# A recommender tower: two samples per product pass, pairs taken as a ring, and one-hot compares shared out anew

### What is the reference?

```python
e = jnp.stack([tbl_f[ids[:, f]] for f in range(27)], axis=1)     # 512 x 27 x 128
dot = jnp.einsum('bnd,bmd->bnm', e, e)
z = dot.reshape(512, 27 * 27)[:, [i * 27 + j for j in range(1, 27) for i in range(j)]]   # 351 pairs
h = jnp.concatenate([z, dense_ctx], axis=1)                      # 351 + 16 = 367 columns
h = jnp.maximum(h @ W_top1 + b_top1, 0.0)                        # 512 wide
h = jnp.maximum(h @ W_top2 + b_top2, 0.0)                        # 256 wide
y = h @ W_top3                                                   # 1 wide
```

### What was edited?

Compares: VectorE makes seven of the eight mask blocks and ScalarE one. Of VectorE's seven, three are still one `tensor_tensor`, whose second operand lies in PSUM, and four are `tensor_scalar` operations of one block each. There are four table buffers in place of five. VectorE copies only groups from the tenth on that have an odd number; ScalarE copies the others.

Order: nine groups stand among the whole-table steps and none directly before the first fill; before, ten stood there and two more before the first fill.

Products: a pass takes two samples as both operands, 64 by 54 columns, and all of a chunk's products lie in one PSUM tile of four banks. Of the four blocks of a pass the two on the diagonal are used. VectorE transposes straight out of PSUM, once for each of the two samples, appends the first 13 slots once more behind the 27, and the pairs are read as a ring: slot i with the slots i+1 to i+13 (modulo 27). Two engines copy two quadrants of 32 partitions each. The weights are reordered on the host, the dense values come in transposed, and the tiles are copied out by one operation.

```diff
 ORDER = (
-    "wwgwwgwwgwwgwwgwwgwwgwwgwwgwwgwwwwgg"
-    "ffffpgffTf1fpg2fTf31gffp2T31gffffp2T3123"
+    "wwgwwgwwwwgwwgwwgwwwwgwwgwwwwgwwg"
+    "ffffpgffffpT1g2gffffpT31g2g3ggffffpT12T3123"
 )
...
-    TABLEBUFS = 5
+    TABLEBUFS = 4
...
-    ACT_BLOCKS = 2
+    ACT_BLOCKS = 1
+    JOINT = 3
     DVE_BLOCKS = BLOCKS - ACT_BLOCKS
...
-        rows_t = sb("rows_t", [P, CHUNKS, P, NF])
+        rows_t = sb("rows_t", [P, CHUNKS, P, QUAD])
...
+        prod_ps = psum("prod_ps", [P, NQ, 2 * QUAD])
...
+        flipped = table_sb[:].rearrange("p k w -> p (k w)")[:, 0:PAIR * TURNS * QUAD].rearrange("p (h w) -> p h w", h=PAIR)
+
+        def ring(q):
+
+            buffer = flipped[QUAD * q:QUAD * (q + 1), q % PAIR, :]
+            return bass.AP(buffer.tensor, buffer.offset + QUAD,
+                           [buffer.ap[0], [QUAD + 1, NF], [QUAD, STEPS_ROUND]])
...
         def dve_turns(n):
 
-            return turns[n][0] == "group" and (turns[n][1] % 2 == 1 if n < LAST_WHOLE else (len(turns) - n) % 2 == 1)
+            return turns[n][0] == "group" and turns[n][1] >= 9 and turns[n][1] % 2 == 1
...
-                bank_free(pe, "fill", x)
+                    wait(pe, flips_done, PAIR * c)
+                    if c == 0:
+                        pe.wait_ge(margins_zero, 1)
                 for k in range(FILLG):
                     m = FILLG * f + k
-                    for s in range(SQ):
-                        sample = rows_t[:, c, SQ * m + s, :]
-                        last = nc.tensor.matmul(fill_bank(x)[QUAD * s:QUAD * s + NF - 1, k, 1:NF],
-                                                sample[:, 0:NF - 1], sample[:, 1:NF], start=True, stop=True)
+                    for g in range(SQ // PAIR):
+                        first = SQ * m + PAIR * g
+                        two = rows_t[:, c, first:first + PAIR, :]
+                        last = nc.tensor.matmul(prod_ps[PAIR * QUAD * g:PAIR * QUAD * (g + 1), m, 0:PAIR * NF],
+                                                two.rearrange("d s i -> d (s i)"), two[:, :, 0:NF],
+                                                start=True, stop=True)
                 last.then_inc(filled, 1)
...
             def pack(c):
-                dve.wait_ge(dve_fill, FILLS // 2 * (c + 1))
-                dve.wait_ge(act_fill, FILLS // 2 * (c + 1))
...
-                flip(c, 1, SPLIT_J, NF)
-                flip(c, 0, 1, SPLIT_J)
-                dve.wait_ge(flipped, 2 * c + 2)
-                for place in DVE_PLACES:
-                    last = copy_pairs(nc.vector.tensor_copy, c, 0, *place)
+
+                dve.wait_ge(filled, FILLS * (c + 1))
...
+                for h in range(PAIR):
+                    nc.vector.transpose(flipped[:, h, 0:NF * QUAD],
+                                        prod_ps[:, :, NF * h:NF * (h + 1)].rearrange("p m j -> p j m")
+                                        ).then_inc(flips_done, 1)
+                dve.wait_ge(flips_done, PAIR * (c + 1))
+                nc.vector.tensor_copy(flipped[:, :, NF * QUAD:TURNS * QUAD], flipped[:, :, 0:STEPS_ROUND * QUAD]
+                                      ).then_inc(rounds_closed, 1)
+                dve.wait_ge(rounds_closed, c + 1)
+
+                wait(dve, tiled, c - 1)
+                for q in DVE_QUADS:
+                    last = copy_ring(nc.vector.tensor_copy, c, q)
                 last.then_inc(dve_packed, 1)
...
             def onehots(k, h):
                 dve.wait_ge(ids_wide_in[k], 16)
 
-                blocks = HALVES[h][:-1]
-                shape = [TP, len(blocks), B]
-                nc.vector.tensor_tensor(onehot[:, k % PARTBUFS, blocks[0]:blocks[-1] + 1, :],
-                                        ids_wide[:, k % TABLEBUFS, :].unsqueeze(1).to_broadcast(shape),
-                                        row_ps[:, blocks[0]:blocks[-1] + 1].unsqueeze(2).to_broadcast(shape),
-                                        ALU.is_equal).then_inc(dve_onehot, 1)
+                if h == 0:
+                    shape = [TP, JOINT, B]
+                    nc.vector.tensor_tensor(onehot[:, k % PARTBUFS, 0:JOINT, :],
+                                            ids_wide[:, k % TABLEBUFS, :].unsqueeze(1).to_broadcast(shape),
+                                            row_ps[:, 0:JOINT].unsqueeze(2).to_broadcast(shape), ALU.is_equal)
+                for b in HALVES[h]:
+                    if JOINT <= b < DVE_BLOCKS:
+                        last = nc.vector.tensor_scalar(onehot[:, k % PARTBUFS, b, :], ids_wide[:, k % TABLEBUFS, :],
+                                                       row_no[:, b:b + 1], None, ALU.is_equal)
+                last.then_inc(dve_onehot, 1)
```

More of the change, by code:

```diff
@@ L45, in slot_order, with ring_places @@
     return sorted(small) + [f for f in range(len(row_counts)) if f not in small]
[L48 to L54, removed]
+def ring_places(n_slots, n_dense):
+    steps, tiles = n_slots // 2, 3
+    firsts = n_slots // tiles
+    dense = [(k * n_dense // tiles, (k + 1) * n_dense // tiles) for k in range(tiles)]
+    return steps, firsts, dense
 def dlrm_tower_kernel(nc, dense, ids, ids_whole, tables, w1, b1, w2, b2, w3, out):
@@ L62, in dlrm_tower_kernel @@
     NG = NF - WHOLE
-    B, NDENSE = dense.shape
+    NDENSE, B = dense.shape
     H1, H2 = w2.shape
@@ L85, in dlrm_tower_kernel @@
     assert all(t.shape[0] == TROWS for t in tables[:WHOLE]) and P * BLOCKS == TROWS
-    PLACES, NPACKED = pair_places(NF, NDENSE)
-    KT = -(-NPACKED // P)
-    KSIZE = [min(P, NPACKED - k * P) for k in range(KT)]
+    STEPS_ROUND, FIRSTS, DENSE = ring_places(NF, NDENSE)
+    KT = len(DENSE)
+    PAIRS = FIRSTS * STEPS_ROUND
+    KSIZE = [PAIRS + hi - lo for lo, hi in DENSE]
+    TURNS = NF + STEPS_ROUND
+    PAIR = 2
+    assert FIRSTS * KT == NF and max(KSIZE) <= P
+    DVE_QUADS, ACT_QUADS = (2, 3), (0, 1)
     HALF = T1 // 2
     assert HALF == T2 == 2 and NF <= QUAD and NF % 2 == 1
-    ACT_BLOCKS = 2
+    ACT_BLOCKS = 1
+    JOINT = 3
     DVE_BLOCKS = BLOCKS - ACT_BLOCKS
-    HALVES = [list(range(h * DVE_BLOCKS // 2, (h + 1) * DVE_BLOCKS // 2)) + [DVE_BLOCKS + h] for h in range(2)]
-    assert ACT_BLOCKS == 2 and DVE_BLOCKS % 2 == 0
+    HALVES = [list(range(h * BLOCKS // 2, (h + 1) * BLOCKS // 2)) for h in range(2)]
+    assert BLOCKS % 2 == 0 and ACT_BLOCKS < BLOCKS // 2
     plan = []
@@ L106, in dlrm_tower_kernel @@
     turns = [(step, x[0] if step == "whole" else x) for step, x in plan
-             if step == "group" or step == "whole" and x[1] == 1]
+             if step in ("group", "tiles") or step == "whole" and x[1] == 1]
     def groups_of(c):
@@ L115, in dlrm_tower_kernel @@
     bank_at = [n % (WIDE_BANKS if n <= LAST_WHOLE else 2) for n in range(len(turns))]
-    fills = [(step, x) for step, x in plan if step in ("fill", "tiles")]
-    fill_at = {t: n for n, t in enumerate(fills)}
     with ExitStack() as ctx:
@@ L141, in dlrm_tower_kernel @@
         onehot = sb("onehot", [TP, PARTBUFS, BLOCKS, B], F32R)
-        prods = sb("prods", [P, NF, NQ])
-        packed = sb("packed", [P, CHUNKS, NPACKED])
-        packed_t = sb("packed_t", [P, KT, P])
+        packed = sb("packed", [P, 2, KT * PAIRS])
+        packed_t = sb("packed_t", [P, KT, B])
         w1_sb = sb("w1_sb", [P, KT, H1])
@@ L154, in dlrm_tower_kernel @@
         turned_ps = [psum(f"turned_ps{i}", [P, TG, P]) for i in range(2)]
[L156 to L161, removed]
-        mlp_ps = [psum("mlp_ps_dve", [P, 4, P]), psum("mlp_ps_act", [P, 4, P])]
-        row_ps = prod_ps[0][:, 3, 0:BLOCKS]
-        def flip_ps(c, i):
-            return (mlp_ps if c == 0 else flipped_ps)[i][:].rearrange("p a b -> p (a b)")
+        prod_ps = psum("prod_ps", [P, NQ, 2 * QUAD])
+        turn_banks = turned_ps + [prod_ps[:, NQ // 4 * i:NQ // 4 * (i + 1), :].rearrange("p (a t) j -> p a (t j)", t=2)
+                                  for i in range(WIDE_BANKS - 2)]
+        mlp_ps = [psum("mlp_ps_dve", [P, 4, P]), psum("mlp_ps_act", [P, 4, P])]
+        row_ps = mlp_ps[0][:, 3, 0:BLOCKS]
+        flipped = table_sb[:].rearrange("p k w -> p (k w)")[:, 0:PAIR * TURNS * QUAD].rearrange("p (h w) -> p h w", h=PAIR)
[3 more added lines that the diff above has]
+                           [buffer.ap[0], [QUAD + 1, NF], [QUAD, STEPS_ROUND]])
         def mlp_bank(c, i):
@@ L193, in dlrm_tower_kernel @@
         minus_row_no_ready = sem("minus_row_no_ready")
-        prod_ps_zero = sem("prod_ps_zero")
+        margins_zero = sem("margins_zero")
         gathered = [sem(f"gathered_c{c}_s{first}") for c, first, _ in GROUPS]
@@ L206, in dlrm_tower_kernel @@
         filled = sem("filled")
-        dve_fill = sem("dve_fill")
-        act_fill = sem("act_fill")
-        flipped = sem("flipped")
+        tiled = sem("tiled")
+        flips_done = sem("flips_done")
+        rounds_closed = sem("rounds_closed")
         dve_packed = sem("dve_packed")
@@ L221, in dlrm_tower_kernel @@
         y_out = sem("y_out")
-        LAYER_IN = 16 * 6
```

(108 more changed lines are left out.)

### What does the profiler show before the change?

How to read it: one execution, slowest core, us unless ns; L and a number is a source line. 1 busy time by engine, 2 the same in 40 slices (tenths; PEclk the granted TensorE clock), 3 DMA queues, 4 the chain that set the end, 5 groups by cost and what they waited for, 6 DMA issues and landing times.

```text
span 116.5 us, 3428 instructions
## 1 busy us (share of the span) xinstructions
PE 92.1 (79%) x1464; PEld 75.7 (65%) x1464; DVE 74.3 (64%) x99; ACT 71.2 (61%) x134; POOL 62.4 (54%) x67
## 2 busy tenths in 40 slices
PE   0029999995997689999999667499979879738892
PEld 0026788883865568888788445399959748637870
DVE  3199999999999999999992133312822442316310
ACT  5199799999999999999931513603432351205120
POOL 3777777767777777877776776776300000000000
PEclk9999999999999999999999999859999999999999
DMA  1889999699988461112111221222100000000000
GB/s 49 261 333 391 388 379 362 203 398 339 374 246 268 140 250 45 45 45 68 45 49 46 56 65 51 56 62 51 45 6 6 0 0 6 6 0 6 0 0 1
DMA packets 7425, 14.96 MB, mean 128 GB/s; under 512 B 2482, under 2 KB 2994, under 8 KB 7411
## 3 DMA queue, kind: packets, MB, share of 16 engines
q1 hardware_dynamic: 5490, 10.82, 26.8%
q0 software_dynamic: 1920, 3.94, 11.6%
HBM read 14.75 MB, written 0.00 MB: 127 GB/s over the span
## 4 chain that ended last, share of the span: by engine, by line
POOL 40%; PE 26%; issue 19%; DVE 6%; DMA 4%; ACT 3%; DVEq 0%; ACTq 0%
POOL rows L307 40%; PE prod_ps L360 10%; PE mlp_ps_dve L386 5%; PE mlp_ps_act L386 3%; DVE flipped_ps L448 3%; PE turned_ps L386 3%; DMA rows<-in_tbl,ids_sb 2%; ACT prods L421 2%; PE turned_ps L347 2%; DMA ids_sb<-in_ids 2%; PE turned_ps L398 1%; DVE packed L426 1%; DVE prods L421 1%; PE prod_ps L371 1%; PE mlp_ps_dve L406 1%
## 5 line engine op out<-in xcount | busy, mean ns | idle before, releaser
L307 POOL DMA_INDIRECT rows<-in_tbl,ids_sb x60 | 61.7, 1028 | 19.2 <-issue 18.0
L506 DVE TENSOR_TENSOR onehot<-ids_wide,prod_ps 128x1536 fp32r<-128x1536 int32 x24 | 40.9, 1745 | 3.2 <-DMA ids_wide<-in_ids_whole 3.2
L334 PE MATMUL turned_ps<-onehot,table_hi 128*128 128x512 f32 x56 | 17.3, 435 | 8.0 <-ACT table_hi L557 8.0
L360 PE MATMUL prod_ps<-rows_t 128*26 128x26 f32 x1024 | 12.7, 193 | 7.0 <-issue 6.0
L566 ACT ACTIVATE distance<-ids_wide,minus_row_no 128x512 f32<-128x512 int32 x24 | 16.1, 726 | 3.3 <-DMA ids_wide<-in_ids_whole 3.2
L334 PEld LDWEIGHTS turned_ps<-onehot,table_hi 128*128 128x128 f32 x56 | 11.1, 208 | 10.1 <-issue 7.9
L360 PEld LDWEIGHTS prod_ps<-rows_t 128*26 128x26 f32 x1024 | 10.7, 105 | 9.6 <-issue 7.7
L334 PE MATMUL turned_ps<-onehot,table_lo 128*128 128x512 f32 x56 | 16.1, 411 | 0.0
L498 DVE TENSOR_TENSOR table_lo<-table_sb,table_hi 128x1024 fp32r<-128x1024 f32 x12 | 14.5, 1214 | 0.0
L557 ACT CAST table_hi<-table_sb 128x1024 fp32r<-128x1024 f32 x12 | 12.8, 1070 | 0.6 <-DMA table_sb<-in_tbl 0.6
L334 PEld LDWEIGHTS turned_ps<-onehot,table_lo 128*128 128x128 f32 x56 | 11.1, 200 | 3.2 <-DVE table_lo L498 0.8
(11 more groups left out here) (52 smaller groups left out, 95.4 us busy)
## 6 DMA issues: line engine op xcount, KB each, us to landing
table_sb<-in_tbl SPq DMA_DIRECT2D x12, 512.0 KB, 6.9
ids_wide<-in_ids_whole SPq DMA_DIRECT2D x12, 256.0 KB, 5.8
rows<-in_tbl,ids_sb POOLq DMA_INDIRECT x60, 3.7
w_sb<-in_w SPq DMA_DIRECT2D x1, 768.0 KB, 7.8
w_sb<-in_w SPq DMA_DIRECT2D x1, 512.0 KB, 7.8
packed<-in_dense SPq DMA_DIRECT2D x1, 32.0 KB, 7.1
ids_sb<-in_ids SPq DMA_DIRECT2D x1, 30.0 KB, 1.8
w_sb<-in_w SPq DMA_DIRECT2D x1, 1.0 KB, 7.6
```

What stands on the lines that cost most here:

```text
L307: nc.gpsimd.indirect_dma_start(out=rows[:, c % ROWBUFS, slot - WHOLE, :], out_offset=None, in_=tables[slot][:, :], in_offset=bass.Indirect ...
L334: last = nc.tensor.matmul(ps[:].rearrange("d a b -> d (a b)")[:, 0:B], part[:, k % PARTBUFS, b * P:(b + 1) * P], onehot[:, k % PARTBUFS, b ...
L360: last = nc.tensor.matmul(fill_bank(x)[QUAD * s:QUAD * s + NF - 1, k, 1:NF], sample[:, 0:NF - 1], sample[:, 1:NF], start=True, stop=True)
L506: nc.vector.tensor_tensor(onehot[:, k % PARTBUFS, blocks[0]:blocks[-1] + 1, :], ids_wide[:, k % TABLEBUFS, :].unsqueeze(1).to_broadcast(sh ...
```

### How long did it take before?

| what | value |
|---|---|
| median of 3 runs | 118.36 us (118.18 to 121.07) |
| the profiled execution's own time | 118.39 us |
| span of its trace | 116.5 us |
| PE busy | 92.1 us (79%) |
| PEld busy | 75.7 us (65%) |
| DVE busy | 74.3 us (64%) |
| ACT busy | 71.2 us (61%) |
| POOL busy | 62.4 us (54%) |
| mean granted TensorE clock | 0.984 |

### Faster or slower?

Run time went up by 11.9%.

The changed kernel takes 132.51 us (median of 4 runs, 131.97 to 133.67) against 118.62 us for the kernel before, a ratio of 1.119 with a 95% interval of 1.109 to 1.128. It is slower, and the time lies outside the forecast range. The span of the trace grew from 116.5 to 131.2 us.

What follows compares the result with a forecast made beforehand. VectorE was taken to set the pace until about 64 us, then TensorE. Sum: 118.4 - 6 (product stage) - 1.5 (fewer groups) - 1 (chain behind) + 2 (gathers held up), about 112.0 us, range 107.0 to 117.5.

Steps and rivals of the forecast that it cites:

- Behind the products with the tables the chain is TensorE's, and the halts between banks disappear, net 1 us: After the table products: halts of 0.73 and 2.04 us and bank copies vanish, longer transposes count against it; net gain 1 us.
- A one-block compare costs 0.35 us: VectorE's mask compares: 0.35 us per block, estimated between 0.29 and 0.58 us, giving 52 us for twelve tables.
- the product stage gains 6 us: Table products: VectorE's work falls from 56.4 to 52 us, TensorE then takes over, so about 6 us come off.
- fewer groups 1.5 us: Before the first fill: fewer groups save the wait for a late gather and a turn, about 1.5 us.
- The rate of the new compare: VectorE's one-block compare from SBUF: the skill's table lets it run at twice the rate, 0.29 against 0.58 us a block.
- Half as many passes, each twice as wide, cost as much: TensorE's product passes per chunk: half the number at twice the width should cost as much as before.
- Two transposes take 2.5 us per chunk: Transposes of a chunk: from 832 to 1,728 columns, from 1.2 to 2.5 us, blocking the next fill.
- The new compares may hold GpSimd up, 2 to 6 us: Gathers: compares lock GpSimd out of a shared port, last chunk loses 2 to 6 us; chance 0.35, 2 us put in.

### Why was the prediction wrong?

The main cause: the new step order puts the pack of a chunk (the transposes and copies of its pairs) ahead of the tiles of the chunk before it (those pairs turned, as layer 1 needs them). ScalarE follows this order, so its copy of ready tiles waited behind ring copies (its share of the pack) whose input VectorE was still making, and TensorE's layer 1 waited for that copy: 12.9 us in three waits (4.42, 3.97 and 4.50 us). Moving the tiles ahead of the pack in that order, and layer 3 of one loop with them, took the kernel from 132.51 to 118.00 us, equal to the kernel before (ratio 1.000, 0.996 to 1.005).

The account by the traces: the product passes start 3.6 us earlier (62.25 against 65.87 us), while the rest takes 18.3 us more. The first three layers 1 waited 12.9 us against 0.84 us before (two waits of 0.42 us), which is 12.1 us more, and lasted 5.47, 5.16 and 5.46 us along the chain against 3.89, 2.92 and 2.92 us, 6.4 us more. Together that is 18.5 us, so that everything else about cancels.

The order is not the whole miss. With the tiles and layer 3 moved ahead, the time of 118.00 us is still 6 us above the forecast of 112.0: the product passes start only 3.5 us earlier than before, and what follows takes 53.8 us in place of 50.6. In it the passes take 1 us more per chunk and layer 2 waits 3.0 us for VectorE's Relu of layer 1, which stands behind its pack, while TensorE's waits ahead of the passes, behind the first of them, fell only from 6.5 to 3.1 us.

From 15 us to the first product passes of the kernel before, TensorE waited for gathers only (who waited for them, us, times; all between 28 and 66 us):

```profile
PE flipped_ps L347: 3.2, 3
PE turned_ps L347: 1.6, 3
```

Point by point:

- "Behind the products with the tables the chain is TensorE's, and the halts between banks disappear, net 1 us": this step failed. The prediction priced the pack at the length of its transposes and saw that it would block the next products, but not what stood behind the pack in the queues of ScalarE and VectorE: the copy of ready tiles, for which layer 1 waited 12.9 us where the forecast had no wait, and another 6.4 us of layer 1 at the lower clock behind these waits. The halts between banks did disappear, but the waits for the tile copy are twice as long (12.9 us against 6.5 us of idle time ahead of the product passes before).
- The lower clock was not foreseen at all. Behind the idle stretches TensorE's granted clock was 0.50 to 0.54 in layer 1, that is nearly all of it at 1.2 GHz in place of 2.4. With useless products filling the same waits the clock stayed at 1.00, layer 1 took 2.8 us, and the time fell by 6.4 us to 126.06 us although more was computed. The Trainium skill, "TensorE: Matmul & The Clock Gate", section "HAM oscillation — how this bites in real kernels", names idle gaps of TensorE as what lowers its clock; the clock of 0.51 behind the first wait agrees. The trace of the kernel before had shown it once: behind halts of 1.25 and 1.57 us its first layer 1 ran at 0.73 and took 3.89 us in place of 2.92.
- "A one-block compare costs 0.35 us, the product stage gains 6 us, and fewer groups 1.5 us": the compares were sized about right, the gain was not. Four compares took 1.66 us together, about 0.40 us each from start to start, and VectorE needs 4.38 us per table, 52.6 us for twelve (forecast: 52 us). But the product passes start only 3.6 us earlier, not 7.5. The forecast took VectorE for what set the pace. VectorE was indeed busy without a gap until about 61 us, but from 15 us to the first product passes TensorE had only 4.8 us of idle time to give, and all of it ended on gathers, none on a compare. In the changed kernel TensorE's idle time there is 2.4 us and its work 1.2 us shorter, which is the 3.6 us. TensorE's products for one table take 3.65 us (sixteen at 0.91 us for four). With the old compares and shares of the group copies put back in the kernel with the tiles and layer 3 moved ahead, the passes start 2.2 us later (64.59 against 62.40 us), so these are worth about 2.2 us; that is still 1.3 us ahead of the kernel before, close to the 1.5 us forecast for fewer groups. The new order does keep one group directly before the first product passes (it is turned at 60.98 us); they wait 0.67 us for ScalarE's copy of the last whole table.
- The rate of the new compare: 0.40 us against the 0.58 us of a block in the three-block compare is faster, but not twice as fast. The Trainium skill, "VectorE: DVE Perf Modes", section "The perf-mode tier table (the rule you actually need)", gives a `tensor_scalar` on fp32 in SBUF a mode of twice the rate; the compare here reads int32, and it gained less than that.
- "Half as many passes, each twice as wide, cost as much": not so. A chunk's 128 recorded passes (two for each product) take 3.96 us, 31 ns each, against 0.73 us for 64 of the old ones, 11.4 ns each, or 2.9 us for a chunk. That is 1 us more per chunk.
- "Two transposes take 2.5 us per chunk": they took 2.05 us. The whole of VectorE's pack is 4.2 us, with the appended slots (0.6 us) and the ring copies (1.5 us), which the forecast did not mention.
- "The new compares may hold GpSimd up, 2 to 6 us", of which 2 us stand in the sum: half right. The gathers ended at 86.5 us in place of 82.4. With the old compares and shares put back they ended at 83.9 us in place of 86.4. But no wait of TensorE behind 60 us ended on a gather, and the earlier ones that did (0.74 and 0.81 us) are shorter than the 4.8 us before, so the 2 us did not come. The Trainium skill, "SBUF — State Buffer", section "Who interferes with whom", says that a VectorE operation in a mode of two ports holds GpSimd off a shared pair; the slower gathers beside the new compares agree.

Not settled is why the wider passes need 31 ns. A kernel with the old passes and the new order was not tried.

### What carries over to other kernels?

When steps are reordered across chunks, write down the queue of each engine, not only of the one on the path, and look for short work that is ready behind long work that is not: a 0.5 us copy behind a pack held TensorE for 4.4 us. Price an idle stretch of TensorE with what runs behind it, since the clock of the next layer may be half; here that added half again to the cost of the waits. What a faster engine can give is bounded by the idle time that the next engine still has, read from its own rows: here TensorE had 4.8 us to give, where the forecast took 6 us from the compares alone.

### What did the runs show of the hardware?

- Three waits of 4.0 to 4.5 us cost another 6.4 us through the clock, and filling them with useless products gave that back. A wait of 3.60 us in the kernel with only the tiles moved was followed by a clock of 0.61 in the layer behind it, which took 4.4 us; there, waits of 0.57 and 0.66 us were followed by layers of 2.8 and 2.9 us at a clock of 1.00. In the kernel before, a layer behind halts of 1.25 and 1.57 us ran at 0.73.
- Beside the one-block compares on VectorE a gather took a median of 1.057 us, and 0.947 us with the old compares and shares of the group copies in the same step order. Within the trace of the changed kernel gathers took 1.05 to 1.23 us from 16 us up to the last compare and, but for one of 1.22 us, 0.94 to 0.95 us from 59 us on.
- A recorded pass of 54 columns with 64 columns of weights took 31 ns, 2.7 times one of 26 by 26 columns (11.4 ns).
